# Attention of a decoder layer: softmax weights transposed by a round trip through DRAM and VectorE 32x32 transposes instead of TensorE transposes, with the later products of a round placed anew

## The chip, the cores and the metric

The kernel runs on one core of a Trainium2 chip. A core has TensorE (PE: matrix products), VectorE (DVE), ScalarE (ACT), GpSimd (POOL) and SyncE (SP), which issues the DMAs here. The metric is the device time of one execution in microseconds (us), lower is better; three runs are summarised by their median.

## The reference

One decoder layer over x of 8 sequences x 256 tokens x 512 columns, in float32. Only the first of its three blocks, self-attention, is touched:

```python
q = jnp.einsum('bse,ehd->bshd', x, wq)          # 16 heads of 128; k and v alike
qn, kn = rms_norm(q, q_scale), rms_norm(k, k_scale)
attn = jax.nn.softmax(jnp.einsum('bqhd,bkhd->bhqk', qn, kn), axis=-1)
out = jnp.einsum('bhqk,bkhd->bqhd', attn, v)
return jnp.einsum('bqhd,hde->bqe', out, wo)
```

After it come a retention block with 4 heads and a mixture of 16 experts (4 per token) with a shared expert; the change leaves both alone.

## The kernel before

`attention` works in 32 rounds: 4 groups of heads (G) by 8 sequences (B), so a round is one sequence of 256 tokens with 4 heads. Round i computes the attention of its sequence and group and, between the pieces of that, the projections of round i+1. Each product in float32 quality is made of three products of float32r parts (`matmul3`: high and low halves, lines 73 to 75), so what is fed to TensorE exists as a high part (written by ScalarE, the `_high` functions) and a low part (written by VectorE, the `_low` functions).

A round on TensorE is written out by hand in `body`: `score(u)` gives the 256x256 scores of head u (6 matmuls of 256 columns), `project(j, n)` one of six projections of the next round (12 matmuls of 512 columns), `flip_probs(u)` turns the softmax weights of head u with four 128x128 transposes by the identity (L446), `weigh(u)` multiplies them with v (6 matmuls of 256 columns), `flip(j)` transposes the next round's q and k (16 transposes), and `output` multiplies the heads' results with wo (24 matmuls of 512 columns, added to x by VectorE in `add_output`).

The softmax of head u runs over four engines: VectorE `maxima` (L660), ScalarE `exponentials` (two activations with row sums, L555), VectorE `invert_sums` (L665), GpSimd `normalise` (L775). Then TensorE `flip_probs`, ScalarE `pT_high`, VectorE `pT_low`, TensorE `weigh`, ScalarE `oT_high`, VectorE `oT_low` (L675). `oT_bank` is one buffer, so `weigh(u)` waits for `oT_low(u-1)`. `probs` has two buffers. `project(j, n)` for n >= 2 waits for `scale_rows(j, n-2)` on VectorE, which empties its bank.

Every engine runs its instructions in the written order and stops at the first wait that is not met, so the order in each engine's `body` decides who waits behind whom. SP issues the load of the next round's tokens (`load_xt`, 1 MB), a clearing store of 1 MB that a later block needs (`clear`, rounds 0 to 23), and weight loads for the next group of heads (`load_raw`). In three rounds around each change of group ScalarE and VectorE also split the new weights (`split_some`). In the last group VectorE adds `final_stats` (two bn_stats) at the end of each round.

Of the kernel before, what the change touches and what calls it, by code (L numbers as in the profile page):

```python
# [15 lines left out]
P = 128  # L16
# [5 lines left out]
HG = 4  # L22
# [18 lines left out]
HI, LO = 0, 1  # L41


class Space:


    def __init__(self, nc, prefix):
        self.nc, self.prefix, self.ctx = nc, prefix, ExitStack()

# [12 lines left out]
    def sem(self, name):  # L62
        return self.ctx.enter_context(self.nc.semaphore(f"{self.prefix}_{name}"))
# [14 lines left out]
def make_constants(nc, ident, neg_half):  # L78

    with Space(nc, "const") as s:  # L80
# [4 lines left out]
        def _(pool):  # L85
# [5 lines left out]
            pool.wait_ge(done, 3)  # L91

# [151 lines left out]


def attention(nc, x, stats, xt, w, w_raw, ident, neg_half, xt_dram, wqkv, wo, q_scale, k_scale, slot_rows):
# [9 lines left out]
    with Space(nc, "attn") as s:  # L256
# [12 lines left out]
        probs = s.sb("probs", [P, 2, 2, S])  # L269
# [5 lines left out]
        pT_bank = bank[4]  # L275
        oT_bank = bank[5]
        flip_bank = [bank[2], bank[3], bank[6], bank[7]]
        out_bank = [bank[4], bank[6]]
# [23 lines left out]
        p_flipped = s.sem("p_flipped")  # L302
# [13 lines left out]
        def rounds(eng, first, body, between=None):  # L316
# [16 lines left out]
            body(G * B - 1, B - 1, G - 1, more=False, last=True)  # L333

# [14 lines left out]
        def _(sp):  # L349
# [16 lines left out]

            def clear(n):

                sp.dma_start(slot_rows.rearrange("(n p r) e -> n p (r e)", p=P, r=ZERO_ROWS)[bass.ds(n, 1), :, :]
                             .rearrange("n p f -> (n p) f"), zeros[:, :]).then_inc(slots_cleared, 16)  # L370

            sp.dma_start(scale_in[:, 0:1], q_scale.rearrange("(p a) -> p a", a=1)).then_inc(scales_loaded, 16)
# [3 lines left out]
            sp.wait_ge(zeros_ready, 1)  # L376
            with sp.Fori(0, G - 1) as g:
                load_xt(g * B + 1, 1)
# [3 lines left out]
                with sp.Fori(1, B - 1) as b:  # L382
                    load_xt(g * B + b + 1, b + 1)
                    clear(g * B + b)
                load_raw(g, 2)
# [3 lines left out]
            with sp.Fori(0, B - 1) as b:  # L389
                load_xt(b + ((G - 1) * B + 1), b + 1)  # L390
            sp.wait_ge(slots_cleared, 16 * CLEARS)

        @block.tensor
        def _(pe):
# [20 lines left out]
            def flip(j):  # L415

                pe.wait_ge(qk_ready, QK * j + QK)
                if not isinstance(j, int) or j > 0:
                    pe.wait_ge(exp_ready, HG * j)
                    pe.wait_ge(added, 2 * j - 2 + AHEAD)  # L420
                for u in range(HG):
                    for c in range(2):
# [15 lines left out]
            def flip_probs(i, u):  # L438
                pe.wait_ge(probs_ready, HG * i + (u + 1))
                if u == 0:  # L440
                    pe.wait_ge(added, 2 * i + AHEAD)
                else:
                    pe.wait_ge(pT_ready, HG * i + u)
                for kt in range(2):
                    for tile in range(2):
                        last = nc.tensor.transpose(pT_bank[:, kt * S + tile * P:kt * S + (tile + 1) * P],  # L446
                                                   probs[:, u % 2, tile, kt * P:(kt + 1) * P], ident[:, :])
                last.then_inc(p_flipped, 1)

            def weigh(i, u):  # L450
                pe.wait_ge(pT_ready, HG * i + (u + 1))
                if u == 0:
                    pe.wait_ge(v_ready, 2 * i + 2)
                else:
# [7 lines left out]
            def output(i, g, more):  # L462
                pe.wait_ge(oT_ready, HG * i + HG)
                pe.wait_ge(w_ready, quarters(g, 0))
                for tile in range(2):
                    if tile == 1 and more:
                        pe.wait_ge(qkT_ready, HG * i + (HG + 3))
                    for u in range(HG):
                        toks = slice(tile * P, tile * P + P)
                        cols = slice(u * E, (u + 1) * E)  # L470
                        last = matmul3(nc, out_bank[tile][:, :], oT[:, u, HI, toks], oT[:, u, LO, toks],
                                       w[:, 3, HI, cols], w[:, 3, LO, cols], u == 0, u == HG - 1)
                    last.then_inc(out_done, 1)

            def body(i, b, g, more=True, refill=None, last=False):
                j = i + 1
                new = g if refill == "v" else None
                score(i, 0)
                if more:
                    project(j, 0, new)  # L480
                score(i, 1)
                if more:
                    project(j, 1, new)
                flip_probs(i, 0)
                score(i, 2)
                if more:
                    project(j, 2, new)
                weigh(i, 0)
                flip_probs(i, 1)
                score(i, 3)  # L490
                if more:
# [12 lines left out]
                output(i, g, more)  # L504
# [9 lines left out]
        def _(act):  # L514
# [30 lines left out]
            def qkT_high(j, u):  # L545
                act.wait_ge(flipped, HG * j + (u + 1))
                nc.scalar.activation(qT[:, u, HI, :], flip_bank[u][:, 0:S], ACT.Copy, scale=scale[:, 0:1])
                nc.scalar.activation(kT[:, u, HI, :], flip_bank[u][:, S:2 * S], ACT.Copy).then_inc(qkT_hi, 1)

            def exponentials(i, u):  # L550
                act.wait_ge(max_ready, HG * i + (u + 1))
                if u >= 2:
                    act.wait_ge(p_flipped, HG * i + (u - 1))
                for tile in range(2):
                    last = nc.scalar.activation(probs[:, u % 2, tile, :], score_bank[u % 2][:, tile * S:(tile + 1) * S],  # L555
# [1727 lines left out]
```

## Time and profile before

| | |
|---|---|
| median of three runs | 2445.45 us (2445.17 to 2451.28) |
| span of the profiled execution, first to last instruction | 2445.3 us |
| busy share of the span: PE, DVE, ACT, POOL | 94%, 58%, 41%, 19% |
| attention rounds in the span, about | 65 to 1125 us |
| transposes of softmax weights (L446) | 512, median 273 ns each |

The profiled execution is listed with its span alone, which lies within 0.2 us of the median. Durations of matmuls overlap, because they are pipelined: what one costs is the distance from its start to the next one's start, not its duration. Idle time of an engine costs only where other work waits for it.

### The profile page before, as it was taken

The page shows a single profiled execution, that of the slowest core. Times are in us where ns is not written, and L with a number is a line of the kernel's source. Part 1 is how long each engine was busy: PE and PEld are TensorE (multiplying, and loading weights), DVE is VectorE, ACT ScalarE, POOL GpSimd, SP SyncE. Part 2 cuts the span into 40 slices and gives each one's busy share as a digit, 9 for nine tenths or more (in the row PEclk, how much of TensorE's full clock was granted, in tenths as well). Part 3 has the DMA queues.
Part 4 walks back from the last instruction along what each step waited for, and adds up shares of the span by engine and source line. Part 5 has one row for each costly group of instructions (what it writes and reads, how often), then busy time and mean ns, then how long its engine had stood idle before and what let it go on. Part 6 is the DMA issues. An engine that isn't in the chain of part 4 may idle for free. (4 is left out here: it accounts for less than half of the span.)

```text
span 2445.3 us, 41090 instructions
## 1 busy us (share of the span) xinstructions
PE 2294.9 (94%) x14032; PEld 2021.1 (83%) x14032; DVE 1409.2 (58%) x2484; ACT 1011.3 (41%) x2099; POOL 459.4 (19%) x445
## 2 busy tenths in 40 slices
PE   3899999999999999996869799999999999999997
PEld 2788878887888888884757599999999999999986
DVE  5555565556655665555667454256666666665455
ACT  2444444444444544443432212145555555554111
POOL 1222222222222222221024106400000000000343
PEclk9999999999999999996989899999999999999998
DMA  7322132223211300000134327558777777877565
GB/s 282 114 69 68 54 119 69 69 69 120 75 54 59 103 35 34 34 17 23 46 110 129 134 112 287 208 171 244 239 244 242 241 242 240 242 240 249 166 230 206
DMA packets 155218, 347.69 MB, mean 142 GB/s; under 512 B 9377, under 2 KB 92961, under 8 KB 142497
## 3 DMA queue, kind: packets, MB, share of 16 engines
q1 hardware_dynamic: 144928, 313.49, 40.0%
q0 software_dynamic: 10240, 33.56, 4.0%
q8 instruction: 29, 0.48, 0.1%
q14 instruction: 21, 0.16, 0.0%
HBM read 250.02 MB, written 87.56 MB: 138 GB/s over the span
## 5 line engine op out<-in xcount | busy, mean ns | idle before, releaser
L73 PE MATMUL attn_bank<-weights_w,weights_xt 128*128 128x512 f32 x768 | 311.2, 405 | 13.2 <-PEq L54 7.4
L75 PE MATMUL attn_bank<-weights_w,weights_xt 128*128 128x512 f32 x768 | 304.4, 396 | 0.0
L74 PE MATMUL attn_bank<-weights_w,weights_xt 128*128 128x512 f32 x768 | 303.8, 396 | 0.0
L771 POOL TENSOR_TENSOR attn_rms<-attn_sums,all_neg_half 128x4 f32<-128x4 f32 x128 | 132.4, 1035 | 767.7 <-DVE attn_sums L637 767.7
L73 PE MATMUL moe_gate<-moe_hT,moe_g_w 128*128 (+2 forms) x916 | 258.5, 282 | 10.3 <-DVE moe_g_w L2007 10.3
L74 PE MATMUL moe_gate<-moe_hT,moe_g_w 128*128 (+2 forms) x916 | 258.9, 283 | 0.0
L75 PE MATMUL moe_gate<-moe_hT,moe_g_w 128*128 (+2 forms) x916 | 258.8, 283 | 0.0
L75 PE MATMUL moe_up<-moe_hT,moe_u_w 128*128 (+2 forms) x916 | 258.8, 283 | 0.0
L74 PE MATMUL moe_up<-moe_hT,moe_u_w 128*128 (+2 forms) x916 | 258.2, 282 | 0.0
L73 PE MATMUL moe_up<-moe_hT,moe_u_w 128*128 (+2 forms) x916 | 258.0, 282 | 0.0
L555 ACT ACTIVATE attn_probs<-attn_bank,attn_neg_max 128x256 f32<-128x256 f32 x256 | 119.1, 470 | 292.7 <-DVE attn_neg_max L660 292.7
L1861 POOL DMA_INDIRECT moe_got<-slot_out,moe_slot x64 | 68.0, 1062 | 799.7 <-DMA slot_out<-moe_y 705.2
L637 DVE TENSOR_REDUCE attn_sums<-attn_squares 128x4 f32<-128x516 f32 x128 | 88.4, 690 | 201.9 <-ACT attn_squares L535 201.4
L73 PE MATMUL moe_down<-moe_d_w,moe_act_w 128*128 128x512 f32 (+1 forms) x458 | 186.5, 407 | 14.1 <-DVE moe_act_w L2030 11.4
L73 PEld LDWEIGHTS moe_gate<-moe_hT,moe_g_w 128*128 128x128 f32 (+1 forms) x916 | 170.3, 186 | 13.9 <-DMA moe_hT<-xt_scratch 10.4
L74 PE MATMUL moe_down<-moe_d_w,moe_act_w 128*128 128x512 f32 (+1 forms) x458 | 181.2, 396 | 0.0
L73 PEld LDWEIGHTS attn_bank<-weights_w,weights_xt 128*128 128x128 f32 x768 | 146.8, 191 | 41.5 <-issue 9.9
L75 PE MATMUL moe_down<-moe_d_w,moe_act_w 128*128 128x512 f32 (+1 forms) x458 | 180.3, 394 | 0.0
L75 PEld LDWEIGHTS attn_bank<-weights_w,weights_xt 128*128 128x128 f32 x768 | 146.0, 190 | 33.7
L74 PEld LDWEIGHTS moe_gate<-moe_hT,moe_g_w 128*128 128x128 f32 (+1 forms) x916 | 170.2, 186 | 3.1
L75 PEld LDWEIGHTS moe_gate<-moe_hT,moe_g_w 128*128 128x128 f32 (+1 forms) x916 | 170.2, 186 | 0.0
L73 PEld LDWEIGHTS moe_up<-moe_hT,moe_u_w 128*128 128x128 f32 (+1 forms) x916 | 169.8, 185 | 0.0
(269 smaller groups left out, 5558.5 us busy)
## 6 DMA issues: line engine op xcount, KB each, us to landing
moe_d_raw<-in_w_down SPq DMA_DIRECT2D x47, 768.0 KB, 5.3
moe_g_raw<-in_w_gate SPq DMA_DIRECT2D x47, 704.0 KB, 6.1
moe_u_raw<-in_w_up SPq DMA_DIRECT2D x47, 704.0 KB, 5.6
moe_hT<-xt_scratch SPq DMA_DIRECT2D x32, 1024.0 KB, 5.5
weights_xt<-xt_scratch SPq DMA_DIRECT2D x31, 1024.0 KB, 6.6
slot_rows<-attn_zeros SPq DMA_DIRECT2D x24, 1024.0 KB, 8.5
moe_x_rows<-slot_rows SPq DMA_DIRECT2D x47, 512.0 KB, 4.6
slot_out<-moe_y SPq DMA_DIRECT2D x47, 512.0 KB, 6.0
```

What stands on the lines that cost most here:

```text
L73: nc.tensor.matmul(out, a_hi, b_lo, start=start, stop=False)
L74: nc.tensor.matmul(out, a_lo, b_hi, start=False, stop=False)
L75: return nc.tensor.matmul(out, a_hi, b_hi, start=False, stop=stop)
L555: last = nc.scalar.activation(probs[:, u % 2, tile, :], score_bank[u % 2][:, tile * S:(tile + 1) * S], ACT.Exp, bias=neg_max[:, u, tile:ti ...
L637: nc.vector.reduce_sum(sums[:, n, :], squares[:, n % 2, :, :], AX_X).then_inc(summed, 1)
L771: nc.gpsimd.tensor_tensor(rms[:, n, :], sums[:, n, :], neg_half[:, 0:HG], ALU.pow).then_inc(rms_ready, 1)
L1861: nc.gpsimd.indirect_dma_start(out=got[:, t % 2, k, :], out_offset=None, in_=slot_out, in_offset=bass.IndirectOffsetOnAxis(ap=slot[:, t, k ...
```

## The change

The softmax weights of a head no longer go through TensorE. GpSimd's normalised weights, kept in another layout, are stored by SP to a DRAM scratch (`shuffle`), loaded back so that each 32x32 block lies in its place, turned block by block by one VectorE instruction (`turn`), and split into high and low parts from there (`pT_high`, `pT_low` read SBUF now and no longer PSUM). k is written in a permuted column order to suit. The store is 256 KB in pieces of 64 floats, 256 bytes (128 partitions x 8 pieces); the load is 256 KB in 128 pieces of 2 KB. TensorE's `weigh(u)` and `output` move: all four scores and four projections first, `weigh` after them, `output` cut by head between the rest. VectorE and ScalarE get v ahead of q and k at the end of the round, and the sums are inverted directly after the maxima. The bank of head 3's flip is now that of `oT`.

```diff
+            def shuffle(i, u):
+                turned, stored = HG * i + (u - 1), 16 * HG * i + 16 * (u + 1)
...
+                sp.wait_ge(probs_ready, HG * i + (u + 1))
+                sp.dma_start(p_dram[u % 2, :, :, :].rearrange("q (t p) k -> p (q t) k", p=P),
+                             probs[:, u % 2, :, :, :].rearrange("p q t k -> p (q t) k")).then_inc(p_stored, 16)
+                if not isinstance(i, int) or i > 0 or u >= 2:
+                    sp.wait_ge(p_turned, turned)
+                sp.wait_ge(p_stored, stored)
+                sp.dma_start(p_blocks[:, u % 2, :, :],
+                             p_dram[u % 2, :, :, :].rearrange("q (t b) k -> (q t) (b k)", t=BLOCK)).then_inc(
+                    p_loaded[u % 2], 16)
...
             def body(i, b, g, more=True, refill=None, last=False):
...
+                for u in range(HG):
+                    score(i, u)
+                    if more:
+                        project(j, u, new)
                 weigh(i, 0)
-                flip_probs(i, 1)
-                score(i, 3)
-                if more:
-                    project(j, 3, new)
-                weigh(i, 1)
-                flip_probs(i, 2)
                 if more:
                     project(j, 4, new)
-                weigh(i, 2)
-                flip_probs(i, 3)
+                weigh(i, 1)
+                output(i, g, 0)
                 if more:
                     project(j, 5, new)
+                weigh(i, 2)
+                output(i, g, 1)
                 weigh(i, 3)
                 if more:
                     flip(j)
-                output(i, g, more)
+                output(i, g, 2)
+                output(i, g, 3)
...
+            def turn(i, u):
+
+                dve.wait_ge(p_loaded[u % 2], 32 * i + 16 * (u // 2 + 1))
+                if not isinstance(i, int) or i > 0 or u > 0:
+                    dve.wait_ge(pT_ready, HG * i + u)
+                nc.vector.transpose(p_full[:, :, :].rearrange("p k (t b) -> p b k t", t=BLOCK),
+                                    p_blocks[:, u % 2, :, :].rearrange("p b (k r) -> p b k r", k=2)).then_inc(
+                    p_turned, 1)
...
             def body(i, b, g, more=True, refill=None, last=False):
                 j = i + 1
                 maxima(i, 0)
+                invert_sums(i, 0)
...
                 if more:
+                    v_low(j, 0)
+                    v_low(j, 1)
                     for u in range(HG):
                         qkT_low(j, u)
-                    v_low(j, 0)
-                    v_low(j, 1)
                 split_some(g, refill, 8)
                 add_output(i, b, 0)
                 add_output(i, b, 1)
```

On VectorE, in the middle of a plain round, this stood from the maxima of head 2 on before (`attn_neg_max` maxima, `attn_qk` scaled rows for the next round's q and k, `attn_sums` sums of squares, `attn_inv_sum` inverted row sums, `attn_oT` and `attn_pT` the low parts):

```order
L660 TENSOR_REDUCE attn_neg_max<-attn_bank 128x2 [waits attn_scored]
L641 TENSOR_TENSOR attn_qk<-attn_bank,attn_rms 128x512 [waits attn_rms_ready]
L636 REGISTER_ALU
L637 TENSOR_REDUCE attn_sums<-attn_squares 128x4 [waits attn_squared]
L665 RECIPROCAL attn_inv_sum<-attn_row_sum 128x2 [waits attn_exp_ready]
L675 TENSOR_TENSOR attn_oT<-attn_bank,attn_oT 128x256 [waits attn_oT_hi]
L669 TENSOR_TENSOR attn_pT<-attn_bank,attn_pT 128x512 [waits attn_pT_hi]
```

Nothing in this piece waits for a DMA. In the same place, with the change, the turn of head 0 stands between the maxima of head 2 and all that followed them:

```order
L698 TENSOR_REDUCE attn_neg_max<-attn_bank 128x2 [waits attn_scored]
L707 ISA
L710 STREAM_TRANSPOSE attn_p_full<-attn_p_blocks 128x8x64 [waits attn_pT_ready,attn_p_loaded0]
L679 TENSOR_TENSOR attn_qk<-attn_bank,attn_rms 128x512 [waits attn_rms_ready]
L703 RECIPROCAL attn_inv_sum<-attn_row_sum 128x2 [waits attn_exp_ready]
L716 TENSOR_TENSOR attn_pT<-attn_p_full,attn_pT 128x512 [waits attn_pT_hi]
L674 REGISTER_ALU
L675 TENSOR_REDUCE attn_sums<-attn_squares 128x4 [waits attn_squared]
```

The scaling of the next round's rows and the inverted sums of head 2 now come after an instruction that waits for head 0's load (`attn_p_loaded0`).

Further down VectorE's round, the turn of head 2 stands ahead of the low part of head 0's result:

```order
L707 REGISTER_ALU
L710 STREAM_TRANSPOSE attn_p_full<-attn_p_blocks 128x8x64 [waits attn_pT_ready,attn_p_loaded0]
L723 TENSOR_TENSOR attn_oT<-attn_bank,attn_oT 128x256 [waits attn_oT_hi]
L679 TENSOR_TENSOR attn_qk<-attn_bank,attn_rms 128x512 [waits attn_rms_ready]
L716 TENSOR_TENSOR attn_pT<-attn_p_full,attn_pT 128x512 [waits attn_pT_hi]
```

`oT_low(0)`, for which `weigh(1)` waits, was behind the inverted sums of head 2 and is now behind the turn of head 2.

On SP, a plain round held the two transfers of the first four rows; the change puts four pairs of store and load behind them (two are shown):

```order
L384 ISA [waits attn_projected]
L384 DMA weights_xt<-xt_scratch 128x2048
L408 ISA
L408 DMA slot_rows<-attn_zeros 128x2048
L391 ISA
L393 DMA p_scratch<-attn_probs 128x8x64 [waits attn_probs_ready]
L396 REGISTER_ALU
L398 DMA attn_p_blocks<-p_scratch 128x512 [waits attn_p_stored,attn_p_turned]
L391 ISA
L393 DMA p_scratch<-attn_probs 128x8x64 [waits attn_probs_ready]
L398 DMA attn_p_blocks<-p_scratch 128x512 [waits attn_p_stored,attn_p_turned]
```

A store stands behind the load of the head before it, and that load waits until its own store has landed.

## Rows read from the trace of the kernel before

**Rows 1.** Busy time by engine in two stretches: length, PE, PEld, DVE, ACT, POOL, clock, DMA.

```profile
268.60:304.00 35.40, 33.34 (x177) 28.13 (x177) 20.87 (x41) 16.30 (x43) 8.51 (x8) 0.95 0.24 77
698.00:730.10 32.10, 31.90 (x178) 27.02 (x177) 17.63 (x36) 14.03 (x38) 8.07 (x8) 1.00 0.21 65
```

**Rows 2.** SP's queue in order of time, the load of the next tokens: start, duration.

```profile
268.64 0.33 SPq L364 DMA_DIRECT2D weights_xt<-xt_scratch  x1
...
371.17 0.33 SPq L364 DMA_DIRECT2D weights_xt<-xt_scratch  x1
...
698.02 0.33 SPq L364 DMA_DIRECT2D weights_xt<-xt_scratch  x1
...
730.11 0.33 SPq L364 DMA_DIRECT2D weights_xt<-xt_scratch  x1
```

**Rows 3.** TensorE in order of time in one plain round: start, duration.

```profile
706.45 0.40 PE L73 MATMUL attn_bank<-weights_w,weights_xt 128*128 128x512 f32 x1
...
709.22 0.28 PE L73 MATMUL attn_bank<-attn_kT,attn_qT 128*128 128x256 f32 x1
...
717.75 0.60 PE L446 MATMUL attn_bank<-all_ident,attn_probs 128*128 128x128 f32 x4
...
718.31 0.28 PE L74 MATMUL attn_bank<-attn_kT,attn_qT 128*128 128x256 f32 x1
...
729.53 0.40 PE L75 MATMUL attn_bank<-weights_w,weights_xt 128*128 128x512 f32 x1
729.77 0.28 PE L73 MATMUL attn_bank<-attn_pT,attn_v 128*128 128x256 f32 x1
...
730.48 1.91 PE L424 MATMUL attn_bank<-all_ident,attn_qk 128*128 128x128 f32 x16
```

**Rows 4.** VectorE in order of time at the start and the end of that round.

```profile
706.07 0.69 DVE L681 TENSOR_TENSOR all_x<-attn_bank,all_x 128x512 f32 x1 [1.48 <-PE attn_bank L75]
706.68 0.69 DVE L660 TENSOR_REDUCE attn_neg_max<-attn_bank 128x2 f32<-128x512 f32 x1
...
731.10 0.42 DVE L675 TENSOR_TENSOR attn_oT<-attn_bank,attn_oT 128x256 fp32r<-128x256 f32 x1 [2.59 <-ACT attn_oT L567]
731.90 0.48 DVE L653 SCALAR_TENSOR_TENSOR attn_qT<-attn_bank,attn_scale,attn_qT 128x256 fp32r<-128x256 f32 x1 [0.38 <-ACT attn_kT L548]
...
734.80 1.27 DVE L648 TENSOR_TENSOR attn_v<-attn_bank,attn_v 128x512 fp32r<-128x512 f32 x2
```

**Rows 5.** ScalarE in order of time: first and last instruction of one head's exponentials.

```profile
707.40 0.47 ACT L555 ACTIVATE attn_probs<-attn_bank,attn_neg_max 128x256 f32<-128x256 f32 x1 [4.73 <-DVE attn_neg_max L660]
...
708.22 0.20 ACT L555 ACTIVATION_READ_ACCUMULATOR attn_probs<-attn_bank,attn_neg_max 128x1 f32 x1
```

**Rows 6.** GpSimd in order of time: one head's normalisation.

```profile
711.88 1.04 POOL L775 TENSOR_TENSOR attn_probs<-attn_probs,attn_inv_sum 128x512 f32<-128x512 f32 x1
```

**Rows 7.** Groups by line and shape, 350 to 1150 us: busy us, mean ns, idle before.

```profile
L628 DVE TENSOR_TENSOR weights_w<-weights_w_raw,weights_w 128x512 fp32r<-128x512 f32 x36 | 29.9, 843 | 0.4
...
L665 DVE RECIPROCAL attn_inv_sum<-attn_row_sum 128x2 f32<-128x2 f32 x96 | 14.9, 156 | 4.3 <-ACT attn_probs L555 4.3
...
L738 DVE BATCH_NORM_STATS2 all_stats<-all_x 128x6 f32<-128x512 f32 x4 | 2.6, 680 | 0.0
...
L1060 DVE TENSOR_SCALAR heads_xn<-all_x,heads_ln_mean,heads_ln_rstd 128x512 f32<-128x512 f32 x2 | 1.0, 540 | 0.0
```

**Rows 8.** DMA issues: KB each, median us from issue to landing.

```profile
mix_xs<-second_xT SPq DMA_DIRECT2D x16, 512.0 KB, 3.6
...
ret_w_raw<-in_ctxT SPq DMA_DIRECT2D x16, 256.0 KB, 3.3
...
heads_decay<-in_decayT SPq DMA_DIRECT2D x4, 256.0 KB, 2.7
...
heads_hw_raw<-in_head_w SPq DMA_DIRECT2D x4, 64.0 KB, 1.8
```

**Rows 9.** TensorE's idle time in a round that splits weights, in order of time.

```profile
298.21 0.39 PE L73 MATMUL attn_bank<-attn_pT,attn_v 128*128 128x256 f32 x1 [1.85 <-DVE attn_pT L669]
```

More of the change, by code:

```diff
@@ L41 @@
 HI, LO = 0, 1
+QUADS = 4
+BLOCK = P // QUADS
 class Space:
@@ L48, in __init__ @@
         self.nc, self.prefix, self.ctx = nc, prefix, ExitStack()
+        self.numbers = []
     def __enter__(self):
@@ L91, in _ @@
             pool.wait_ge(done, 3)
+        return s.numbers
 def moments_from_stats(nc, dve, stats, mean, half, var, eps, step, base, done):
@@ L243, in _, with attention @@
                 nc.scalar.activation(w[:, c, HI, :], w_raw[:, c, :], ACT.Copy).then_inc(w_hi, 1)
-def attention(nc, x, stats, xt, w, w_raw, ident, neg_half, xt_dram, wqkv, wo, q_scale, k_scale, slot_rows):
+        return s.numbers
+def attention(nc, x, stats, xt, w, w_raw, ident, neg_half, xt_dram, wqkv, wo, q_scale, k_scale, slot_rows, p_dram,
+              spent):
     AHEAD = 2
@@ L274, in attention @@
         score_bank = bank[2:4]
[L275 to L278, printed above, removed]
+        oT_bank = bank[6]
+        flip_bank = [bank[2], bank[3], bank[7], bank[6]]
+        out_bank = [bank[4], bank[5]]
         xt_loaded = s.sem("xt_loaded")
@@ L301, in attention @@
         probs_ready = s.sem("probs_ready")
-        p_flipped = s.sem("p_flipped")
+        p_stored = s.sem("p_stored")
+        p_loaded = [s.sem(f"p_loaded{k}") for k in range(2)]
+        p_turned = s.sem("p_turned")
         pT_hi = s.sem("pT_hi")
@@ L365, in load_xt, with shuffles @@
                     "b p l c s -> (b p) l c s")).then_inc(xt_loaded, 16)
+            def shuffle(i, u):
+                turned, stored = HG * i + (u - 1), 16 * HG * i + 16 * (u + 1)
+                if not isinstance(i, int):
+                    stored = sp.to_reg(stored)
+                sp.wait_ge(probs_ready, HG * i + (u + 1))
[7 more added lines that the diff above has]
+                    p_loaded[u % 2], 16)
+            def shuffles(i, to=HG, first=0):
+                for u in range(first, to):
+                    shuffle(i, u)
             def clear(n):
@@ L370, in clear @@
                              .rearrange("n p f -> (n p) f"), zeros[:, :]).then_inc(slots_cleared, 16)
+            for number in spent:
+                sp.sem_clear(range(number, number + 1))
             sp.dma_start(scale_in[:, 0:1], q_scale.rearrange("(p a) -> p a", a=1)).then_inc(scales_loaded, 16)
@@ L436, in score @@
                 last.then_inc(scored, 1)
[L438 to L448, printed above, removed]
             def weigh(i, u):
@@ L460, in weigh, with output @@
                 last.then_inc(o_done, 1)
-            def output(i, g, more):
-                pe.wait_ge(oT_ready, HG * i + HG)
-                pe.wait_ge(w_ready, quarters(g, 0))
-                for tile in range(2):
[L466 to L473, printed above, removed]
+            def output(i, g, u):
+                pe.wait_ge(oT_ready, HG * i + (u + 1))
+                if u == 0:
+                    pe.wait_ge(w_ready, quarters(g, 0))
+                    pe.wait_ge(added, 2 * i + AHEAD)
+                for tile in range(2):
+                    toks = slice(tile * P, tile * P + P)
+                    cols = slice(u * E, (u + 1) * E)
+                    last = matmul3(nc, out_bank[tile][:, :], oT[:, u, HI, toks], oT[:, u, LO, toks],
+                                   w[:, 3, HI, cols], w[:, 3, LO, cols], u == 0, u == HG - 1)
+                    if u == HG - 1:
+                        last.then_inc(out_done, 1)
             def body(i, b, g, more=True, refill=None, last=False):
@@ L578, in body @@
                 split_some(g, refill, 1)
+                exponentials(i, 2)
                 pT_high(i, 0)
-                exponentials(i, 2)
                 if more:
```

131 lines of the change are left out of this document (77 added, 54 removed).

## The prediction

> **What bounds the kernel now.** I read the busy times by stretch first: in a plain attention round TensorE is busy 31.90 of 32.10 us, VectorE 17.63, ScalarE 14.03, GpSimd 8.07, and the DMA engines a fifth [rows 1]. So in attention (some 1,060 of the 2445 us) TensorE is the bound, and what is taken from it counts, if nothing else becomes longer than it. Second, SP's queue gives the length of a round, because one load of tokens is issued in each: 698.02 to 730.11 is 32.09 us. Rounds that also split weights are longer: the three from 268.64 to 371.17 take 102.53, which is 6.3 over three plain ones, and there are three such places, 19 us in all [rows 2]. Third, TensorE in order of time, for the price of each piece; fourth, VectorE, ScalarE and GpSimd in order of time, for the chain that the softmax of one head runs through.
>
> **What the change removes.** The four transposes of one head stand between 717.75 and 718.31, the next product but one. A product of 256 columns takes 0.118 (six from 729.77 to 730.48), so the transposes cost 0.56 - 0.12 = 0.44 us [rows 3]. Four heads give 1.76 us a round, 56 us in 32 rounds, and TensorE's own work is then about 32.09 - 1.76 = 30.3 us a round, at best. If all that is added stayed hidden, the kernel would take 2389 us.
>
> **What it adds: the trip.** A head's weights now go from GpSimd to SP, to DRAM, back, and to VectorE. Neither transfer is in the trace; I bound them by their neighbours. The store writes 1024 pieces of 256 bytes. The copy `mix_xs` moves 1024 pieces too (128 partitions x 8), of 512 bytes, in 3.6 us; `heads_hw_raw` moves 128 pieces of 512 bytes in 1.8 [rows 8]. If a piece costs the same whatever its size, the store takes 3.6. If only bytes count, it takes 1.8 + 1.8 x (256 - 64)/(512 - 64) = 2.6. I take 3.2, nearer the first, since the pieces get smaller and not fewer. The load is the same size as that of `heads_decay`, 256 KB with 2 KB a partition: 2.7, and at most the 3.3 of `ret_w_raw`, which runs behind another transfer; at the low end I put 2.4, between 1.8 and 2.7 [rows 8]. SP's waking costs too: the last projection's matmul ends at 729.93 and the DMA that waits for it starts at 730.11 [rows 2, 3], 0.18 with two register instructions; I take 0.15 for each of the two. A trip is 3.2 + 2.7 + 0.3 = 6.2 us (5.3 to 7.2).
>
> The Trainium skill has a rule that speaks against such a store: DMA: Bandwidth & Descriptors, section Specifications, wants at least 512 bytes for line rate, and says that below it the engine reads, modifies and writes. No row here shows a store of such pieces, so this stands as a rival below and not in the sum.
>
> **The turn.** One VectorE instruction over 128x512 floats. The fastest row of that size is 0.54 (SBUF in and out), the slowest 0.84 (two SBUF inputs) [rows 7]; I take 0.69, and for the upper bound twice that, because its output is strided. The Trainium skill (VectorE: DVE Perf Modes, section The three transpose paths) gives 311 ns for 128x128 in bf16, an estimate of 1.24 us for four of them; by that the sum below would be 34 us higher. The same page's section Rules for kernel authors sends 128x128 transposes to TensorE where PSUM will do as the destination.
>
> **Which chain now sets the round.** The trips don't matter one by one (TensorE has projections to do meanwhile), but two of them come one after the other in a round. VectorE runs in order: `invert_sums(2)` stands behind `turn(0)`, which waits for the first trip. So the weights of head 2 can't be normalised or stored before the first trip has ended. `turn(2)` then waits for head 2's trip, and `oT_low(0)` stands behind it. `weigh(1)` waits for `oT_low(0)` (one `oT_bank`), and behind `weigh(1)` on TensorE wait everything else of the round and the next round's flip. From one `weigh(3)` to the next, therefore:
>
> - start of `weigh(3)` 729.77 to the end of the last `oT_low` 731.52: 1.75 [rows 3, 4];
> - VectorE's work behind that, in the new order: two `v_low` 1.27, four heads of `qkT_low` 731.90 to 734.80, 2.90, two `add_output` at 0.61 (706.07 to 706.68): 5.39 [rows 4]. Before, 24 products of `output` lay beside this; now 12 do, so the next round's first maxima come later after its first score;
> - maxima 0.69, exponentials 707.40 to 708.42, 1.02, inversion 0.16, normalisation 1.04: 2.91 [rows 4 to 7];
> - trip of head 0: 6.2;
> - `turn(0)` 0.69, `scale_rows` 0.61 (as `add_output`, same shape), inversion 0.16, normalisation 1.04: 2.50;
> - trip of head 2: 6.2;
> - `turn(2)` 0.69 and `oT_low(0)` 0.42: 1.11;
> - `weigh(1)` 0.71, `output(0)` 1.39 (half a projection), `project(5)` 2.77 (706.45 to 709.22), `weigh(2)` 0.71, `output(1)` 1.39: 6.97 [rows 3];
> - six handovers between engines, at 0.04 (maxima end at 707.37, exponentials start at 707.40) [rows 4, 5]: 0.24.
>
> Sum 20.87 + 12.4 = 33.27 us against 32.09: 1.18 longer, though TensorE has 1.76 less to do. TensorE then waits about 3 us a round, at `project(3)` (its `scale_rows(1)` is behind `turn(0)`) and `weigh(1)`.
>
> **The sum.** 31 rounds x 1.18 = +37. The weight splits' 19 us mostly vanish, since VectorE does them while it waits for loads: -15, keeping one instruction per change of group on the chain and a little more. In the last group two bn_stats of 0.68 [rows 7] stand between `add_output` and the next round's maxima, now on the chain: 7 x 1.2 = +8. The last round has no projections to lie beside a trip; I give it +3, half a trip. The longer layouts cost nothing on GpSimd, which is idle for 24 of 32 us, and and `pT_low`, which now reads SBUF (0.84 as in row L628 [rows 7]), lies beside the wait for head 2's trip. Profiled: 2445.3 + 37 - 15 + 8 + 3 = 2478; its span is 0.2 below the median, so I say 2478.
>
> **The rivals.** (1) The trip is short, and the change gains. Each 0.1 us off a trip gives 0.2 us a round, 6 us in all; at 5.7 us a trip the change is worth nothing. At 5.3 (2.6 + 2.4 + 0.3) the round is 31.47 and the kernel 2445 - 19 - 4 = 2422. For it: the rows' landings include neighbours' traffic. Against it: the piece count. The full 56 us would need trips of 4.8, below both bounds. (2) The store's pieces are dear (the rule above): at twice the price per piece, 1.8 + 2 x 1.8 = 5.4, the trip is 8.4 and the round 37.7: 2445 + 173 - 4 = 2614. (3) The turn takes 1.4 us: two of them on the chain, 1.4 more a round, 2521. (4) The clock. Where TensorE waited 1.85 us in a row in a splitting round [rows 9], that round's mean granted clock was 0.95 of 35.4 us, 1.8 us lost at the half level, 1.2 GHz; the plain round beside it shows 1.00 [rows 1]. If the new waits did that in every round, 31 x 1.8 = 55 more, 2533; my waits are 1.5 each, somewhat shorter, and part of the loss would lie beside VectorE's waiting.
>
> **How the numbers follow.** A median of this kernel tells about 0.3% (7 us) from no change. Chances: the forecast, with trips of 5.8 to 7, 0.47; no change, trips near 5.7, 0.10; rival 1, 0.21; rival 2, 0.10; rivals 3 and 4 together 0.12. Faster 0.21, same 0.10, slower 0.69. The range reaches from rival 1, 2415, to trips of 7.2 with a slow turn, 2445 + 99 + 43 - 4 = 2583; beyond lie most of rival 2 and a gain above 30 us. The forecast's own range is 2453 to 2530.
>
> **What would show it.** Loads of tokens 33.3 us apart in plain rounds; store and load landing in 3.2 and 2.7; VectorE's largest waits at `turn` with the DMA of `p_blocks` named; TensorE waiting at `project(3)` for `attn_qk` and at `weigh(1)` for `attn_oT`; no splitting round much longer than a plain one. It would be wrong if TensorE stayed at 31 of 32 busy, or if TensorE's waits were at `weigh(0)` for `attn_pT`.

## The result, and the profile after

The changed kernel takes 2483.15 us (median), the kernel before on the same chip 2447.26: a ratio of 1.0146 (95%: 1.0125 to 1.0167), so 36 us slower, where 33 us slower was forecast. One disturbed execution of the changed kernel (4458.62 us) counts in its median and not in the ratio; the others are 2480.03, 2480.71 and 2485.60, and the last of these is the profiled one, with a span of 2483.8 us.

I read the same views as before, in the same order. Busy times by stretch, first for a plain round and then for a round that splits weights (length, PE, PEld, DVE, ACT, POOL, clock, DMA share, GB/s):

```profile
442.70:475.50 32.80, 30.42 (x162) 25.56 (x162) 23.12 (x40) 13.69 (x38) 8.20 (x8) 1.00 0.48 128
305.20:342.90 37.70, 33.12 (x162) 27.66 (x162) 28.07 (x48) 17.04 (x45) 9.36 (x8) 0.91 0.55 168
```

In [rows 1] TensorE was busy for 31.90 of 32.10 us. Now it has 16 instructions fewer and 2.4 us of idle time, and VectorE has 5.5 us more to do. SP's queue in order of time gives the round's length and the trips of head 0 and head 2 (start, duration of the issue):

```profile
442.75 0.34 SPq L384 DMA_DIRECT2D weights_xt<-xt_scratch  x1
...
454.68 0.38 SPq L393 DMA_DIRECT2D p_scratch<-attn_probs  x1
457.31 0.32 SPq L398 DMA_DIRECT2D attn_p_blocks<-p_scratch  x1
...
463.03 0.37 SPq L393 DMA_DIRECT2D p_scratch<-attn_probs  x1
465.65 0.32 SPq L398 DMA_DIRECT2D attn_p_blocks<-p_scratch  x1
...
475.50 0.34 SPq L384 DMA_DIRECT2D weights_xt<-xt_scratch  x1
```

475.50 - 442.75 is 32.75; twelve plain rounds have a mean of 32.76, against 32.06 before. The DMA issues say what each half of a trip takes to land:

```profile
p_scratch<-attn_probs SPq DMA_DIRECT2D x128, 256.0 KB, 2.6
attn_p_blocks<-p_scratch SPq DMA_DIRECT2D x128, 256.0 KB, 2.6
```

VectorE in the same round, from the maxima of head 0 on (the part in brackets is idle time before the instruction, and what ended it):

```profile
451.52 0.68 DVE L698 TENSOR_REDUCE attn_neg_max<-attn_bank 128x2 f32<-128x512 f32 x1
...
460.15 1.15 DVE L710 STREAM_TRANSPOSE attn_p_full<-attn_p_blocks 128x512 f32<-128x512 f32 x1 [1.41 <-DMA attn_p_blocks<-p_scratch]
461.15 0.67 DVE L679 TENSOR_TENSOR attn_qk<-attn_bank,attn_rms 128x512 f32<-128x512 f32 x1
461.75 0.14 DVE L703 RECIPROCAL attn_inv_sum<-attn_row_sum 128x2 f32<-128x2 f32 x1
462.08 1.47 DVE L716 TENSOR_TENSOR attn_pT<-attn_p_full,attn_pT 128x512 fp32r<-128x512 f32 x1 [0.19 <-ACT attn_pT L600]
...
466.50 1.56 DVE L716 TENSOR_TENSOR attn_pT<-attn_p_full,attn_pT 128x512 fp32r<-128x512 f32 x1
...
468.59 1.12 DVE L710 STREAM_TRANSPOSE attn_p_full<-attn_p_blocks 128x512 f32<-128x512 f32 x1
469.57 0.39 DVE L723 TENSOR_TENSOR attn_oT<-attn_bank,attn_oT 128x256 fp32r<-128x256 f32 x1
...
470.49 0.66 DVE L716 TENSOR_TENSOR attn_pT<-attn_p_full,attn_pT 128x512 fp32r<-128x512 f32 x1
472.83 1.15 DVE L710 STREAM_TRANSPOSE attn_p_full<-attn_p_blocks 128x512 f32<-128x512 f32 x1 [1.68 <-DMA attn_p_blocks<-p_scratch]
```

The trip of head 0 runs from the end of the normalisation, 453.61 + 1.04 = 454.65, to the turn at 460.15: 5.5 us. The trip of head 2 starts with the store at 463.03, its load is issued at 465.65, and as the four loads of this round landed in 2.7 to 2.8 us, it is there at 468.35 to 468.45; the turn of head 2 at 468.59 doesn't wait for it any more. The longest wait on VectorE is the last one, 1.68 us at the turn of head 3 (472.83), but it costs nothing here: TensorE starts `weigh(2)`, which needs what stands behind that turn, without a wait. A turn takes 1.15 us. Two of the low parts (L716) take 1.5 us and not 0.66. GpSimd's normalisations in those moments:

```profile
453.61 1.04 POOL L829 TENSOR_TENSOR attn_probs<-attn_probs,attn_inv_sum 128x512 f32<-128x512 f32 x1 [16.64 <-DVE attn_inv_sum L703]
...
461.96 1.04 POOL L829 TENSOR_TENSOR attn_probs<-attn_probs,attn_inv_sum 128x512 f32<-128x512 f32 x1 [2.73 <-DVE attn_inv_sum L703]
...
466.47 1.04 POOL L829 TENSOR_TENSOR attn_probs<-attn_probs,attn_inv_sum 128x512 f32<-128x512 f32 x1 [1.23 <-DVE attn_inv_sum L703]
```

The long low parts (462.08, 466.50) lie exactly where a normalisation has just begun (461.96, 466.47); each ends about 0.55 us after it. Last, TensorE's waits in the round:

```profile
461.88 0.50 PE L78 MATMUL attn_bank<-weights_w,weights_xt 128*128 128x512 f32 x1 [0.90 <-DVE attn_qk L679]
466.38 0.50 PE L78 MATMUL attn_bank<-weights_w,weights_xt 128*128 128x512 f32 x1 [0.77 <-DVE attn_qk L679]
470.11 0.36 PE L78 MATMUL attn_bank<-attn_pT,attn_v 128*128 128x256 f32 x1 [0.71 <-DVE attn_oT L723]
```

They are `project(3)`, `project(4)` and `weigh(1)`; together 2.38 us. In the splitting round the largest one names another instruction (TensorE and VectorE, in order of time, a fence each):

```profile
332.29 0.79 PE L78 MATMUL attn_bank<-weights_w,weights_xt 128*128 128x512 f32 x1 [3.11 <-DVE weights_w L666]
```

```profile
330.58 1.58 DVE L666 TENSOR_TENSOR weights_w<-weights_w_raw,weights_w 128x512 fp32r<-128x512 f32 x1
```

**Where the 36 us are.** From the first load of tokens to the first load of the next block the profiled execution is 30.5 us longer (76.02 to 1157.69 against 76.82 to 1127.96). What follows is the same code in both kernels and took 8.8 us more in this execution; over the profiles of the experiments below that part varied from 1317 to 1332 us, so I don't count it as the change's.

### The profile page after: what moved, and what is told of

Same layout as the page of the kernel before. It is cut to its first block and busy times, and to the rows that moved or that the text cites. A ratio compares the mean times of both kernels' runs of the same rounds, so it can differ in the third digit from the quotient of the medians.

```text
span 2483.8 us, 41008 instructions
## 1 busy us (share of the span) xinstructions
PE 2248.4 (91%) x13520; PEld 1973.5 (79%) x13520; DVE 1578.3 (64%) x2612; ACT 1004.9 (40%) x2099; POOL 465.9 (19%) x445
## 3 DMA queue, kind: packets, MB, share of 16 engines
HBM read 283.58 MB, written 121.11 MB: 163 GB/s over the span
## 5 line engine op out<-in xcount | busy, mean ns | idle before, releaser
L829 POOL TENSOR_TENSOR attn_probs<-attn_probs,attn_inv_sum 128x512 f32<-128x512 f32 x128 | 133.9, 1046 | 700.8 <-DVE attn_inv_sum L703 700.8
L710 DVE STREAM_TRANSPOSE attn_p_full<-attn_p_blocks 128x512 f32<-128x512 f32 x128 | 146.7, 1146 | 88.5 <-DMA attn_p_blocks<-p_scratch 88.4
```

What stands on the lines that cost most here:

```text
L710: nc.vector.transpose(p_full[:, :, :].rearrange("p k (t b) -> p b k t", t=BLOCK), p_blocks[:, u % 2, :, :].rearrange("p b (k r) -> p b k r ...
L829: nc.gpsimd.tensor_tensor(probs[:, u % 2, :, :, :], probs[:, u % 2, :, :, :], inv_sum[:, u, :].unsqueeze(1).unsqueeze(3).to_broadcast([P, ...
```

## The experiments

The theory that I tested (A): the round is now set by a chain in which VectorE's in-order queue stands still at the turn of head 0 until a trip has ended, and what TensorE needs stands behind it. Its rivals: VectorE's added work by itself is the bound; or the new placement on TensorE, the traffic or the clock slow the round. Each ratio is to the kernel before on the same chip.

**1. The first trip freed.**

```diff
                 maxima(i, 2)
-                turn(i, 0)
                 if more:
                     scale_rows(j, 1)
                 invert_sums(i, 2)
+                turn(i, 0)
```

> The changed kernel with two instructions moved on VectorE: the scaling of the next round's rows (head 1) and the inverted sums of head 2 stand ahead of the turn of head 0, not behind it. Nothing else differs. Theory A (a round is set by one trip through DRAM on which VectorE's whole queue waits): the normalisation of head 2 no longer waits for the first trip, the idle time of VectorE at the turns falls from 1.4 and 1.7 us to under 1, rounds of 31.4 to 31.7 us instead of 32.75, about 2450 us (2440 to 2460). Theory B (VectorE's added work as a whole, or the traffic and the clock, set the round): the same sum of work in another order, 2480 to 2486 as before.

Measured: 2471.07 us, ratio 1.0100 (1.0067 to 1.0132); plain rounds of 32.0 to 32.3. The direction is that of theory A, the size is a third of it: VectorE's wait at the turn of head 0 fell from 1.41 to 0.23 us in one round, but that at the turn of head 3 stayed (1.78). TensorE in that round:

```profile
493.28 0.50 PE L78 MATMUL attn_bank<-weights_w,weights_xt 128*128 128x512 f32 x1 [1.44 <-DVE attn_qk L679]
497.00 0.36 PE L78 MATMUL attn_bank<-attn_pT,attn_v 128*128 128x256 f32 x1 [0.70 <-DVE attn_oT L723]
```

The wait at `project(3)` is gone, but the one at `project(4)` has grown from 0.77 to 1.44: behind the wait for the trip lies a second limit, VectorE's queue itself (turn, stretched low part, turn), only 0.6 us shorter.

**2. No trip.** SP signals store and load as done without a transfer; the turned weights are zeros, so the output leaves the softmax weights out.

```diff
-                sp.dma_start(p_dram[u % 2, :, :, :].rearrange("q (t p) k -> p (q t) k", p=P),
...
+                sp.sem_inc(p_stored, 16)
...
-                sp.dma_start(p_blocks[:, u % 2, :, :],
...
+                sp.sem_inc(p_loaded[u % 2], 16)
```

> The changed kernel without the transfers of the weights: SP signals store and load as done at once, and the buffer that the turns read holds zeros, so the attention output leaves the softmax weights out. Every instruction of the engines stays, in the order of the changed kernel. Theory A (the trips' length sets the round): rounds of 29.7 to 30.4 us, 2380 to 2405 us. Theory B (VectorE's added 1.14 us turns and stretched low parts set it, the trips lie beside them): 31.5 us or more a round, 2445 or more. The low parts of the weights should still take 1.5 us where GpSimd normalises, if it is GpSimd and not the DMA that slows them.

Measured: 2424.17 us, ratio 0.9903 (0.9874 to 0.9932); rounds of 31.3. Both theories missed the size: 1.45 us a round belongs to the trips. VectorE hardly waits at the turns any more, and still TensorE waits for its queue at `project(4)` and `weigh(1)`, 0.47 and 0.70 us in one round, so 31.3 is what the queue sets without any trip. VectorE's turns and low parts (group of instructions: count, busy us, mean ns, idle before):

```profile
L708 DVE STREAM_TRANSPOSE attn_p_full<-attn_p_blocks 128x512 f32<-128x512 f32 x87 | 100.9, 1160 | 2.1
L714 DVE TENSOR_TENSOR attn_pT<-attn_p_full,attn_pT 128x512 fp32r<-128x512 f32 x88 | 93.2, 1060 | 14.2 <-ACT attn_pT L598 11.6
```

The low parts still have a mean of 1060 ns with no trip running, so it isn't these transfers that stretch them.

**3. GpSimd short.** Normalisation on 2 columns only, as the expectation says.

```diff
-                nc.gpsimd.tensor_tensor(probs[:, u % 2, :, :, :], probs[:, u % 2, :, :, :],
...
+                nc.gpsimd.tensor_tensor(probs[:, u % 2, 0, :, 0:2], probs[:, u % 2, 0, :, 0:2],
```

> The changed kernel with GpSimd normalising 2 columns of each head's weights, not 512 elements a partition (the output leaves the normalisation out); every wait and every other instruction stays. Theory A (VectorE's low parts of the weights take 1.5 us, not 0.69, because GpSimd's normalisation of another head runs beside them): all of them 0.65 to 0.72 us, and the rounds 1.5 to 2.5 us shorter than 32.75, since each trip also starts 0.9 us sooner: 30.3 to 31.3, about 2400 to 2440 us. Theory B (the DMA's writes or the buffer's place slow them): half of them still at 1.5 us, and only the 0.9 us of the earlier start gained, about 2455.

Measured: 2428.73 us, ratio 0.9932 (0.9915 to 0.9949); rounds of 31.0 to 31.4, theory A, within its range of times. The low parts as a group, and then the turn of head 2 in one round:

```profile
L716 DVE TENSOR_TENSOR attn_pT<-attn_p_full,attn_pT 128x512 fp32r<-128x512 f32 x87 | 59.9, 688 | 14.6 <-ACT attn_pT L600 12.2
```

```profile
481.21 1.13 DVE L710 STREAM_TRANSPOSE attn_p_full<-attn_p_blocks 128x512 f32<-128x512 f32 x1 [0.81 <-DMA attn_p_blocks<-p_scratch]
```

With GpSimd out of the way every low part takes 0.69 (88.9 us in 84 of them, 1058 ns, in the changed kernel over the same stretch). And now the turn of head 2 does wait for its trip: with VectorE's queue shorter, two trips in series set the round, as the prediction had them. The forecast's chain gives the length too: two normalisations of 0.23 for 1.04 take 1.6 us off 32.8, 31.2.

The Trainium skill has the rule for this: SBUF — State Buffer, section Who interferes with whom, says that a `tensor_tensor` with both inputs in SBUF contends with GpSimd's reads, and its section SBUF: two separate sides calls the shared ports an exclusive lock held for the whole instruction. The trace agrees: the low part ends about its own 0.6 us after GpSimd's end. The turn, which has one input, is hardly touched: in a round of experiment 6 the two turns that run beside a normalisation take 1.23 us, the two others 1.16.

**4. A contiguous turn.** The tokens of the weights' columns come in another order, so the attention output is permuted. (The changed kernel's turn writes floats that follow each other 8 apart, not 32 as the expectation says.)

```diff
-                nc.vector.transpose(p_full[:, :, :].rearrange("p k (t b) -> p b k t", t=BLOCK),
+                nc.vector.transpose(p_full[:, :, :].rearrange("p k (b t) -> p b k t", t=BLOCK),
```

> The changed kernel with the turn's output written in the order in which its blocks are read, one token order of the weights' columns changed for it (so the rows of the attention output come out permuted within a head); all else equal. Theory A (the strided writing, 32 floats apart in groups, is what makes the turn take 1.14 us where 0.69 was forecast): turn 0.6 to 0.7 us, about 1 us a round less, 2450 to 2460 us. Theory B (a 128x512 float turn costs 1.1 us whatever its output): turn 1.08 to 1.2 us, 2480 to 2486 us.

Measured: 2448.18 us, ratio 1.0002 (0.9987 to 1.0018); rounds of 31.6 to 32.0. The turns:

```profile
L710 DVE STREAM_TRANSPOSE attn_p_full<-attn_p_blocks 128x512 f32<-128x512 f32 x87 | 61.4, 706 | 61.3 <-DMA attn_p_blocks<-p_scratch 60.9
```

Theory A, 2 us below its range: 0.71 us against 1.15. The turn alone is as cheap as the forecast took it to be (0.69); the strided output costs 0.44 a time, and without it the kernel takes 35 us less, nearly the whole loss. It is not the only cause: experiments 2, 3 and 6 leave the strided output and take off 54 to 67 us, as they shorten the same chain elsewhere, so these sizes don't add up.

**5. The placement alone.** From the kernel before, TensorE's transposes kept; the other engines' orders and the PSUM banks suit the new order.

```diff
+                for u in range(HG):
+                    if u >= 2:
+                        flip_probs(i, u - 2)
+                    score(i, u)
+                    if more:
+                        project(j, u, new)
                 weigh(i, 0)
-                flip_probs(i, 1)
...
+                flip_probs(i, 2)
+                if more:
+                    project(j, 4, new)
                 weigh(i, 1)
-                flip_probs(i, 2)
...
+                flip_probs(i, 3)
+                output(i, g, 0)
...
```

> The kernel before, with TensorE's transposes of the weights kept, and only the new placement: output cut by head between the weightings and projections, v split ahead of q and k, each head's four transposes put two heads behind its scores. No trip through DRAM, no turn on VectorE. Theory A (the placement is worth something by itself, and the trip is what costs): TensorE keeps 31.9 us of work a round, so rounds of 31.8 to 32.0 and 2425 to 2440 us, the gain being mostly in the rounds that split weights. Theory B (the slower chain comes from the placement): as slow as the changed kernel, 2470 to 2490.

Measured: 2409.01 us, ratio 0.9853 (0.9835 to 0.9872), 16 us below the range of theory A. Busy times in a plain round, of this kernel and, of the kernel before, in one of the same place:

```profile
456.39:487.73 31.34, 31.34 (x178) 27.13 (x177) 17.89 (x36) 13.70 (x38) 8.19 (x8) 1.00 0.21 67
```

```profile
467.38:499.43 32.05, 31.86 (x178) 27.03 (x177) 17.63 (x36) 14.03 (x38) 8.06 (x8) 1.00 0.21 65
```

The same 178 TensorE instructions take 31.34 us here and 32.05 before, though TensorE was busy for 31.86 then. A busy TensorE isn't one at its peak: from start to start, a projection took 2.77 us where nothing was late, and 3.11 ahead of the first `flip_probs` and 2.99 ahead of `weigh(2)` in that round. Of the bundle that was measured as 36 us slower, a placement of this kind is thus worth 35 us to the good, and the changed kernel with its trip and turn lies about 71 us above it (36 us slower and 35 us faster, each against the kernel before on the same chip).

**6. An order written for the trips.** TensorE, GpSimd and SP as in the changed kernel; on VectorE (and ScalarE alike):

```diff
                 maxima(i, 2)
-                turn(i, 0)
                 if more:
                     scale_rows(j, 1)
                 invert_sums(i, 2)
-                pT_low(i, 0)
+                turn(i, 0)
                 if more:
                     sum_squares(j, 2)
                 split_some(g, refill, 2)
+                pT_low(i, 0)
                 maxima(i, 3)
-                turn(i, 1)
                 if more:
                     scale_rows(j, 2)
+                split_some(g, refill, 3)
                 invert_sums(i, 3)
+                turn(i, 1)
...
```

> The changed kernel with the orders of VectorE and ScalarE written anew so that each turn stands at least one head's maxima and inverted sums behind the trip it waits for, and the next round's maxima stand ahead of nothing they don't need. TensorE, GpSimd, SP and all sizes are those of the changed kernel. Theory A (the waits of VectorE's queue are what makes the change slower, not the instructions themselves): rounds of 30.2 to 30.6 us, 2405 to 2420 us, so faster than the kernel before. Theory B (VectorE's added work or its stretched instructions beside GpSimd are the bound): not under 32 us a round, 2460 to 2486.

Measured: 2416.33 us, ratio 0.9873 (0.9842 to 0.9904); rounds of 30.5. Theory A, within its ranges: the same instructions, 67 us less. The groups:

```profile
L717 DVE STREAM_TRANSPOSE attn_p_full<-attn_p_blocks 128x512 f32<-128x512 f32 x90 | 107.6, 1195 | 15.8 <-DMA attn_p_blocks<-p_scratch 15.0
L723 DVE TENSOR_TENSOR attn_pT<-attn_p_full,attn_pT 128x512 fp32r<-128x512 f32 x89 | 61.5, 691 | 39.8 <-ACT attn_pT L600 39.8
```

The turns still take 1.2 us, but wait for DMA little (15.0 us in 90), and the low parts no longer coincide with a normalisation.

**7. Order and contiguous turn, columns put back on TensorE.**

```diff
-                                   v[:, kt, LO, u * D:(u + 1) * D], pT[:, u % 2, HI, kt, :],
-                                   pT[:, u % 2, LO, kt, :], kt == 0, kt == 1)
+                                   v[:, kt, LO, u * D:(u + 1) * D],
+                                   pT[:, u % 2, HI, kt, :].rearrange("p (b t) -> p t b", t=BLOCK),
+                                   pT[:, u % 2, LO, kt, :].rearrange("p (b t) -> p t b", t=BLOCK),
+                                   kt == 0, kt == 1)
```

> The order written for the trips, with the turn's output contiguous as well, and TensorE reading the weights' columns in permuted order in the weightings (8 floats in a row become 32 floats apart), so that the result is the reference's. Theory A (the turn is 0.7 us, and reading with a stride costs TensorE nothing): TensorE's remaining wait of 0.67 us a round at the weighting of head 1 goes, rounds of 29.8 to 30.0, 2390 to 2402 us. Theory B (TensorE reads strided columns more slowly): a weighting takes more than the 0.7 us of the kernel before, and at twice that the rounds are 32 us or more, above 2450.

Measured: 2443.08 us, ratio 1.0001 (0.9989 to 1.0014); rounds of 32.09. Theory B, 7 us below the time that it gave. A product of the weightings, and two starts that follow each other:

```profile
L79 PE MATMUL attn_bank<-attn_pT,attn_v 128*128 128x256 f32 x176 | 70.4, 400 | 0.0
```

```profile
462.77 0.40 PE L79 MATMUL attn_bank<-attn_pT,attn_v 128*128 128x256 f32 x1
463.00 0.40 PE L80 MATMUL attn_bank<-attn_pT,attn_v 128*128 128x256 f32 x1
```

0.23 from start to start where a product of 256 columns took 0.118 [rows 3]; 24 of them make up to 2.7 us; the round is 2.35 longer than the 29.74 of the next experiment.

**8. The same, columns put back on the way out of PSUM.**

```diff
-                nc.scalar.activation(oT[:, u, HI, :], oT_bank[:, 0:S], ACT.Copy).then_inc(oT_hi, 1)
+                nc.scalar.activation(oT[:, u, HI, :].rearrange("p (t b) -> p t b", t=BLOCK),
+                                     oT_bank[:, 0:S].rearrange("p (b t) -> p t b", t=BLOCK), ACT.Copy).then_inc(oT_hi, 1)
...
```

> As the one before, but TensorE reads the weights straight, and ScalarE and VectorE put the result's columns back in order as they read them from PSUM (oT_high and oT_low read with a stride of 32 floats and write contiguously). Theory A (a strided read costs these engines nothing): oT_low 0.42 us and 2390 to 2402 us as the other. Theory B (reads at a stride cost like the turn's strided writes, about 1.6 times): oT_low 0.6 to 0.7 us, four a round, most of it beside TensorE's work, 2400 to 2420 us.

Measured: 2392.85 us, ratio 0.9797 (0.9776 to 0.9818). Groups of VectorE, and a plain round:

```profile
L718 DVE STREAM_TRANSPOSE attn_p_full<-attn_p_blocks 128x512 f32<-128x512 f32 x89 | 63.2, 710 | 41.5 <-DMA attn_p_blocks<-p_scratch 41.1
L731 DVE TENSOR_TENSOR attn_oT<-attn_bank,attn_oT 128x256 fp32r<-128x256 f32 x91 | 38.1, 418 | 35.3 <-ACT attn_oT L605 35.2
```

```profile
446.78:476.52 29.74, 29.74 (x162) 25.34 (x161) 20.50 (x40) 13.58 (x39) 8.19 (x8) 1.00 0.53 141
```

Theory A: `oT_low` takes 0.42 with the strided read as without. TensorE has no idle time left, and its round is 31.34 - 29.74 = 1.6 us shorter than that of experiment 5, which has the transposes on TensorE. That is the change's promise (1.76), here for the first time in the time. Over 31 rounds it would make 50 us, and the medians are 16 apart (2409.01 and 2392.85), because other stretches got longer: the third round takes 36.65 us against 31.34 in experiment 5, two later ones 33.30 and 34.31, those of the last group 30.7 to 31.3, and from the last load of tokens to the next block's first load it is 69.9 against 63.2. Store and load land in 3.2 and 2.8 us in this kernel, more than in the changed one, and it doesn't matter.

**9. The best version.** Experiment 8 and two moves:

```diff
+                load_xt(g * B + 2, 2)
                 clear(g * B)
                 load_raw(g, 0)
                 load_raw(g, 1)
...
                 oT_low(i, 2)
+                if last:
+                    final_stats(i - 1, b - 1)
```

> The kernel with the new orders and the contiguous turn put back in order at PSUM, with two more moves: SP issues the load of the third round's tokens ahead of the clearing store and the two weight loads that stood before it, and VectorE makes the last group's statistics one round later, where it waits for ScalarE anyway. Theory A (what is left over TensorE's own work is in single places: 4.4 us and a slowed projection in the third round, two later rounds of 33.3 and 34.3, about 1 us in each round of the last group): rounds of 29.7 in the last group, the third one near 31, together 12 to 20 us, so 2373 to 2382 us. Theory B (those rounds are long because of the transfers' share or the granted clock, whatever the order): 2390 to 2396 us.

Measured: 2378.67 us, ratio 0.9730 (0.9705 to 0.9756), 65 us faster than the kernel before, within theory A's range. The last group's rounds went from 30.7 to 31.3 down to 29.6 to 30.0, and the third round from 36.65 to 32.55, still above the 31 expected.

## Why the prediction came out, step by step

The time and the sign came out (2478 for 2483, chances 0.69 on slower), but several terms missed, and that the sum came within 5 us is partly luck: the plain rounds cost 0.71 us each and not 1.18 (15 us less over 31), and that was nearly made up by weight splits that saved 12 us less than forecast, a wait that nobody forecast (4 us), and the stretch behind attention.

- **What TensorE saves**: 1.76 us a round were forecast; 1.6 between experiments 5 and 8. Right. Its own work was forecast as 30.3 us a round; it is 29.74. The step "32.09 - 1.76" took the kernel before for one without waits, because its idle time was 0.2 us; experiment 5 shows 0.7 us of lateness inside its busy time.
- **The trip**: 6.2 forecast, 5.5 measured, the length of rival 1, which would have had the kernel faster. The step that failed is the price per piece: 1024 pieces of 256 bytes landed in 2.6 us, which is the forecast's bound by bytes alone, and as fast as the 128 pieces of 2 KB of the load.
- **The turn**: 0.69 forecast, 1.15 measured, inside the bounds and towards rival 3. The duration was right for a contiguous output; the step that failed is putting the stride into the bound and not into the value (experiment 4). The estimate of 1.24 us by the Trainium skill's figure (VectorE: DVE Perf Modes, The three transpose paths) was nearer to the strided turn, but 0.71 is what the contiguous one takes.
- **The chain**: with 5.5 and 1.15 in its places the sum of the prediction gives 33.27 - 2 x 0.7 + 2 x 0.46 = 32.8, and the mean plain round is 32.76. That agreement is better than the account behind it. The first half of the chain is in the trace as forecast: VectorE stands at the turn of head 0, `scale_rows(1)` and the inverted sums of head 2 behind it, TensorE at `project(3)` and `weigh(1)`; a third wait, at `project(4)`, wasn't forecast, and the three make 2.4 us for the 3 forecast. Its second half is not. The turn of head 2 doesn't wait: VectorE's own queue from the first turn to that one (460.15 to 468.59) is 0.1 to 0.2 us longer than the way over the second trip. The forecast missed that limit because it had the low parts as hidden at 0.84, where two of them take 1.5. That 0.84 was itself a mean of unlike instructions: in the kernel before, the 36 of row L628 [rows 7] have a median of 0.68 us, and the longest ones stand beside a normalisation (VectorE and GpSimd, a fence each):

```profile
359.96 1.51 DVE L628 TENSOR_TENSOR weights_w<-weights_w_raw,weights_w 128x512 fp32r<-128x512 f32 x1
```

```profile
359.89 1.04 POOL L775 TENSOR_TENSOR attn_probs<-attn_probs,attn_inv_sum 128x512 f32<-128x512 f32 x1
```

Two limits of nearly the same length explain why undoing one (experiments 1 and 2) gave less than expected, and experiment 3, which shortens the queue, makes the second trip bind.
- **The weight splits**: -15 forecast; failed. The nine splitting rounds (three places of three, as in [rows 2]) are 3.6 us longer than before in all, where nine plain ones are 6.4 longer, so splitting got 3 us cheaper and not 15. VectorE's waits for loads take in only the splits ahead of the turns: in the splitting round shown, the turn of head 0 (323.67) waits for nothing, but the splits behind the turns lengthen the queue. `project(4)` waits 3.11 us for them there, and the round takes 37.7 us, where no splitting round much longer than a plain one was forecast.
- **Not forecast**: one round early in each of the first three groups loads its tokens behind the clearing store and weight loads, 34.2 us against 32.0; beyond the plain 0.7 this is 4.4 us in three rounds. These transfers stand behind the last head's trip in SP's queue now, directly ahead of the tokens' load, which then lands late. Experiment 9 moved that load ahead of them.
- **The last group**: +1.2 a round forecast, 33.87 against 32.76, +1.1 measured. **The last round**: +3 forecast; 3.6 from the last load of tokens to the next block's.
- **The sum**: 37 - 15 + 8 + 3 was forecast; 22 (31 x 0.71) - 3 + 4 + 8 + 3, less 2 in the first round, is about 32 measured, against 30.5 in the trace.
- **Rivals**: the short trip (1) had the trip's length and not the gain, and the turn lies between the forecast and rival 3. The dear pieces (2) fell. By the rule of the Trainium skill (DMA: Bandwidth & Descriptors, Specifications) a piece under 512 bytes is read, modified and written; here HBM reads rose from 250.02 to 283.58 MB and writes from 87.56 to 121.11, each by the 33.55 MB of the weights themselves (128 x 256 KB), so no run here shows such extra reads. The clock (4) fell for plain rounds: in the round shown TensorE's longest wait is 0.90 us and the granted clock 1.00. In the splitting round with the wait of 3.11 us it was 0.91.

The margin by which VectorE's queue outlasts the second trip is small but steady: in none of the 19 rounds whose turn of head 2 lies between 369 and 980 us does that turn wait. What stays open: of the 36 us, 30.5 lie in attention in the profiled execution; whether any of the 8.8 behind it belongs to the change wasn't tried.

## What to carry to other kernels

When an instruction that waits for a transfer enters an engine's in-order queue, count what stands behind it, and move it behind everything that does not need it: the same instructions took 2483 us in one order and 2416 in another. A change that bundles a detour with a new placement is two changes; run the placement without the detour, since here a gain of 35 us from the one hid in a loss of 71 us from the other. When the sum of a chain agrees with the time, look in the trace whether each of its waits is there: a second limit of the same length gives the same number.

## What the hardware showed that I had not expected

- **Strides.** A 32x32 block transpose of 128x512 floats took 1.15 us with its output 8 floats apart and 0.71 with a contiguous one. TensorE's products of 256 columns took 0.23 us from start to start with columns 32 floats apart in SBUF, 0.118 without. ScalarE and VectorE read the same stride from PSUM at no cost (`oT_high` 0.37 us in experiments 6 and 8, `oT_low` 0.42 in both). The Trainium skill (SBUF — State Buffer, section Door 1: The DMA port swizzle) says that accesses that stay in one 16-byte line of SBUF, 4 floats, run at full bandwidth and that each crossing to a new line costs; the two SBUF cases agree with it. It also says that matmuls suffer from non-contiguous PSUM access; no run here shows that.
- **One engine's second input.** A VectorE instruction with two SBUF inputs took 1.47 to 1.58 us beside GpSimd's normalisation, 0.69 without, the splits of the weights (L666) too.
- **The clock after a wait.** In experiment 8 TensorE waited 4.39 us for tokens in the third round:

```profile
116.69 0.79 PE L78 MATMUL attn_bank<-weights_w,weights_xt 128*128 128x512 f32 x1 [4.39 <-DMA weights_xt<-xt_scratch]
```

Busy times of the stretch with the wait, of the projection behind it, and of what followed:

```profile
110.00:116.60 6.60, 2.30 (x13) 1.78 (x11) 4.12 (x11) 2.01 (x8) 1.04 (x1) 0.84 0.98 361
116.60:121.70 5.10, 5.01 (x13) 3.96 (x14) 0.00 (x0) 0.00 (x0) 0.00 (x0) 0.53 0.40 92
121.70:127.00 5.30, 5.30 (x30) 4.61 (x29) 3.05 (x6) 2.21 (x6) 2.28 (x3) 1.00 0.08 29
```

The projection took 5.0 us for 2.77 at a granted clock of 0.53, near the half level of 1.2 GHz, and the next stretch stands at 1.00 again: the wait of 4.4 us cost 6.6.
